# Weights turned in SBUF, one GELU of 512 columns a tile, and results written over the normed rows, in an EMA and mixture-of-experts kernel

### What is the reference?

```python
x = _layernorm(x + silu(ema(x) + x * omega))          # over 128, no scale or shift
logits = x @ router_w.T + router_b
topk_vals, topk_idx = jax.lax.top_k(logits, 2); topk_w = softmax(topk_vals)
for e in range(8):
    cw = jnp.sum(jnp.where(topk_idx == e, topk_w, 0.0), axis=-1)
    y = jax.nn.gelu(x @ w1[e].T + b1[e], approximate=False) @ w2[e].T + b2[e]
    out = out + y * cw[:, None]
x = _layernorm(x + _layernorm_wb(out + x, ln_w, ln_b))
```

### What does the change do?

It has three parts. (1) First weights: `w1` is loaded once from HBM in two halves (into the room of `y_sb`), multiplied by `less` on TensorE, which takes row 127 from the other 127, and moved to SBUF; row 127 then holds the bias, and the turned rows of `x` have ones there. This uses that each normed row has mean 0. Each tile's `w1_now` is copied from that SBUF tensor by DMA. (2) GELU: with the bias inside the matmul, one ScalarE instruction of 512 columns takes the place of four of 128 with a bias each. (3) Results: `result` writes into `x2`, the room of the normed rows, and `o_sb` and its waits are gone. The placing tables are changed too: eight turns of `w1` stand at head blocks 1 to 3, and the turns of `w2` move from blocks 1 to 4 to blocks 4 and 5.

```diff
-WS = FF + FC
+WS = FF
+L = D - 1
-XR, WR, YR, GR, OR = 37, 5, 33, 4, 4
+XR, WR, YR, GR = 36, 5, 33, 4
-TURN = {1: [0, 1], 2: [2, 3], 3: [4, 5], 4: [6, 7]}
+TURN1 = {1: [0, 1], 2: [2, 3, 4], 3: [5, 6, 7]}
+TURN = {4: [0, 1, 2, 3], 5: [4, 5, 6, 7]}
-Y_AT = [53, 53, 53, 54, 57, 59, 59, 62, 62, 62, 66, 66, 66, 68, 69, 69]
-Z_AT = [54, 55, 57, 58, 60, 61, 62, 64, 65, 66, 68, 69]
-R_AT = [58, 59, 60, 61, 63, 64, 66, 67, 68, 70]
-T0_AT = [31, 32, 32, 32, 33, 36, 36, 36]
-O_AT = {0: 59, 1: 60, 2: 62, 3: 65, 4: 67, 5: 67, 6: 67, 7: 67, 8: 67, 9: 69, 10: 70, 11: 70}
-A_AT = [0, 0, 0, 5, 9, 11, 16]
-P_AT = {0: 53, 1: 54, 2: 55, 3: 57, 4: 58, 5: 60, 6: 61, 7: 62, 8: 64, 9: 65, 10: 66, 11: 68, 12: 70, 13: 70}
+Y_AT = [53, 54, 54, 55, 57, 59, 59, 60, 64, 66, 66, 68, 70, 70, 70, 70]
+Z_AT = [54, 56, 57, 59, 61, 62, 64, 66, 67, 68]
+R_AT = [57, 60, 61, 63, 64, 66, 67, 70]
+T0_AT = [29, 30, 31, 31, 33, 33, 34, 36]
+O_AT = {0: 64, 1: 64, 2: 64, 3: 65, 4: 68, 5: 68, 6: 68, 7: 70}
+A_AT = [0, 0, 3, 7, 9, 13, 16]
+P_AT = {0: 53, 1: 54, 2: 56, 3: 57, 4: 58, 5: 60, 6: 62, 7: 63, 8: 65, 9: 66, 10: 68, 11: 69, 12: 70}
...
+            sp.dma_start(w1s[:, halves[0]], w1n[:, halves[0]]).then_inc(w1_in[0], 16)
+            load_x_cols(3)
+            sp.dma_start(w1s[:, halves[1]], w1n[:, halves[1]]).then_inc(w1_in[1], 16)
+            sp.dma_start(w1[L:D, :], b1).then_inc(b1_in, 16)
             for k in range(2):
-                cols = slice(k * E * FF // 2, (k + 1) * E * FF // 2)
-                sp.dma_start(w2s[:, cols], w2n[:, cols]).then_inc(w2_in[k], 16)
-            load_x_cols(3)
+                sp.dma_start(w2s[:, halves[k]], w2n[:, halves[k]]).then_inc(w2_in[k], 16)
...
-                at_least(sp, gt_ready, n - WR + 1)
-                sp.dma_start(w1_now[n % WR][:], w1b[:, bass.ds(own_w, WS)]).then_inc(w1_in[n % WR], 16)
+                if n == 0:
+                    sp.wait_ge(w1_moved, E)
+                    sp.wait_ge(b1_in, 16)
+                at_least(sp, z_ready, n - WR + 1)
+                sp.dma_start(w1_now[n % WR][:], w1[:, bass.ds(own_w, FF)]).then_inc(w1_now_in[n % WR], 16)
...
-                sp.dma_start(out[d * CH:(d + 1) * CH, :].rearrange("(k p) d -> p k d", p=P), o_sb[d % OR][:])\
-                    .then_inc(o_out[d % OR], 16)
+                sp.dma_start(out[d * CH:(d + 1) * CH, :].rearrange("(k p) d -> p k d", p=P), x2[:, 2 * d:2 * d + 2, 0:D])\
+                    .then_inc(o_out, 16)
...
-                at_least(act, o_out[d % OR], 16 * (d // OR))
                 for k in range(2):
-                    last = act.activation(o_sb[d % OR][:, k, :], u[d % 2][:, k, :], ACT.Identity,
+                    last = act.activation(x2[:, 2 * d + k, 0:D], u[d % 2][:, k, :], ACT.Identity,
...
-                for c in range(FC):
-                    cols = slice(c * P, (c + 1) * P)
-                    last = act.activation(gt[n % 2][:, cols], bank_z[n % 2][:, cols], ACT.Gelu,
-                                          bias=w1_now[n % WR][:, FF + c:FF + c + 1])
-                last.then_inc(gt_ready, 1)
+                act.activation(gt[n % 2][:], bank_z[n % 2][:], ACT.Gelu).then_inc(gt_ready, 1)
...
+            def move_w1(e):
+                act.wait_ge(w1_turned, e + 1)
+                act.activation(w1[0:L, all_of(e)], turned(e)[0:L, :], ACT.Copy).then_inc(w1_moved, 1)
...
+            def turn_w1(e):
+
+                pe.wait_ge(w1_in[e // (E // 2)], 16)
+                pe.wait_ge(const, 10)
+                at_least(pe, w1_moved, e - 2)
+                pe.matmul(turned(e)[:], less[:], w1s[:, all_of(e)], start=True, stop=True).then_inc(w1_turned, 1)
```

More of the change, by code:

```diff
@@ L81 @@
 SR = 8
[L85 to L91, removed]
-TURN = {1: [0, 1], 2: [2, 3], 3: [4, 5], 4: [6, 7]}
+S_AT = {7: 0, 8: 3, 9: 5, 10: 10, 11: 14, 12: 15, 13: 19, 14: 23, 15: 23}
+Q_AT = {7: 1, 8: 4, 9: 5, 10: 10, 11: 13, 12: 16, 13: 20, 14: 22, 15: 22}
+H_AT = {9: 0, 10: 2, 11: 7, 12: 8, 13: 13, 14: 14, 15: 17}
+T_AT = {8: 0, 9: 1, 10: 6, 11: 7, 12: 11, 13: 17, 14: 18, 15: 22}
+X_AT = {6: 3, 7: 3, 8: 7, 9: 10, 10: 15, 11: 22, 12: 24, 13: 24, 14: 29, 15: 31}
+G_AT = {5: 3, 6: 11, 7: 19, 8: 22, 9: 26, 10: 32}
+C_AT = {5: 4, 6: 11, 7: 17, 8: 23, 9: 24, 10: 26}
+TURN1 = {1: [0, 1], 2: [2, 3, 4], 3: [5, 6, 7]}
+TURN = {4: [0, 1, 2, 3], 5: [4, 5, 6, 7]}
 HEAD = 7
 WARM0 = 14
-Y_AT = [53, 53, 53, 54, 57, 59, 59, 62, 62, 62, 66, 66, 66, 68, 69, 69]
-Z_AT = [54, 55, 57, 58, 60, 61, 62, 64, 65, 66, 68, 69]
-R_AT = [58, 59, 60, 61, 63, 64, 66, 67, 68, 70]
-T0_AT = [31, 32, 32, 32, 33, 36, 36, 36]
-O_AT = {0: 59, 1: 60, 2: 62, 3: 65, 4: 67, 5: 67, 6: 67, 7: 67, 8: 67, 9: 69, 10: 70, 11: 70}
-A_AT = [0, 0, 0, 5, 9, 11, 16]
-EARLY = {23: [0], 24: [1, 2, 3], 27: [4], 29: [5], 30: [6, 7, 8], 31: [9], 32: [10], 33: [11], 36: [12], 38: [13, 14, 15, 16], 40: [17, 18], 45: [19], 55: [20], 63: [21, 22, 23]}
-P_AT = {0: 53, 1: 54, 2: 55, 3: 57, 4: 58, 5: 60, 6: 61, 7: 62, 8: 64, 9: 65, 10: 66, 11: 68, 12: 70, 13: 70}
+Y_AT = [53, 54, 54, 55, 57, 59, 59, 60, 64, 66, 66, 68, 70, 70, 70, 70]
[4 more added lines that the diff above has]
+A_AT = [0, 0, 3, 7, 9, 13, 16]
+EARLY = {22: [0], 23: [1], 24: [2, 3], 25: [4], 27: [5], 28: [6], 29: [7], 30: [8], 32: [9], 33: [10], 34: [11], 35: [12, 13], 37: [14, 15], 39: [16], 40: [17], 42: [18], 47: [19], 49: [20], 51: [21], 57: [22], 58: [23]}
+P_AT = {0: 53, 1: 54, 2: 56, 3: 57, 4: 58, 5: 60, 6: 62, 7: 63, 8: 65, 9: 66, 10: 68, 11: 69, 12: 70}
 POOL = []
@@ L122, in at_least, with ema_moe_kernel @@
         eng.wait_ge(sem, value)
-def ema_moe_kernel(nc, xT, prm, rows, rwT, w1b, w2n, b2, out):
+def ema_moe_kernel(nc, xT, prm, rows, rwT, w1n, b1, w2n, b2, out):
     xs_dram = nc.dram_tensor("slots_in", [NROWS, W], f32).ap()
@@ L140, in ema_moe_kernel @@
         x2 = xw[0]
-        w2_all = sb("w2", [P, E, WS])
+        w1_all, w2_all = sb("w1", [P, E, WS]), sb("w2", [P, E, WS])
+        w1 = w1_all[:].rearrange("p e f -> p (e f)")
         w2 = w2_all[:].rearrange("p e f -> p (e f)")
@@ L152, in ema_moe_kernel @@
         blank = sb("blank", [P, 2 * E, W])
-        ident, cr = sb("ident", [P, P]), sb("cr", [P, D + E])
+        ident, cr, less = sb("ident", [P, P]), sb("cr", [P, D + E]), sb("less", [P, P])
         centre, rwc = cr[:, 0:D], cr[:, D:D + E]
@@ L194, in ema_moe_kernel @@
         gt = [sb(f"gt{k}", [P, FF]) for k in range(2)]
-        y_sb = [sb(f"y_sb{k}", [P, D]) for k in range(YR)]
+        y_all = sb("y_all", [P, YR, D])
+        y_sb = [y_all[:, k, :] for k in range(YR)]
+        w1s = y_all[:].rearrange("p k d -> p (k d)")
         z, zl, sqz = sb("z", [P, 2, D + 1]), sb("zl", [P, 2, D]), sb("sqz", [P, 2, D + 1])
@@ L200, in ema_moe_kernel @@
         w2s = xb[:].rearrange("p t d -> p (t d)")
-        o_sb = [sb(f"o_sb{k}", [P, 2, D]) for k in range(OR)]
         st_d, ve_d = sb("st_d", [P, 2, 6]), [sb(f"ve_d{k}", [P, 4]) for k in range(2)]
@@ L220, in turned, with all_of @@
             return (bank_z + bank_y)[e % 3]
+        def all_of(e):
+            return slice(e * FF, (e + 1) * FF)
         prm_in, row_in, rw_in, b_in = sem("prm_in"), sem("row_in"), sem("rw_in"), sem("b_in")
@@ L241, in ema_moe_kernel @@
         xs_in = [sem(f"xs_in{k}") for k in range(SR)]
-        w1_in = [sem(f"w1_in{k}") for k in range(WR)]
+        w1_now_in = [sem(f"w1_now_in{k}") for k in range(WR)]
+        w1_in, b1_in = [sem(f"w1_in{k}") for k in range(2)], sem("b1_in")
+        w1_turned, w1_moved = sem("w1_turned"), sem("w1_moved")
         xsT_ready, xT_moved = sem("xsT_ready"), sem("xT_moved")
@@ L250, in ema_moe_kernel @@
         zsq_ready, w2_turned, w2_moved = sem("zsq_ready"), sem("w2_turned"), sem("w2_moved")
-        o_ready, o_out = sem("o_ready"), [sem(f"o_out{k}") for k in range(OR)]
+        o_ready, o_out = sem("o_ready"), sem("o_out")
         block = ctx.enter_context(nc.Block())
@@ L281, in _ @@
             sp.dma_start(bcol[:], b2).then_inc(b_in, 16)
+            halves = [slice(k * E * FF // 2, (k + 1) * E * FF // 2) for k in range(2)]
+            sp.dma_start(w1s[:, halves[0]], w1n[:, halves[0]]).then_inc(w1_in[0], 16)
+            load_x_cols(3)
+            sp.dma_start(w1s[:, halves[1]], w1n[:, halves[1]]).then_inc(w1_in[1], 16)
+            sp.dma_start(w1[L:D, :], b1).then_inc(b1_in, 16)
             for k in range(2):
-                cols = slice(k * E * FF // 2, (k + 1) * E * FF // 2)
-                sp.dma_start(w2s[:, cols], w2n[:, cols]).then_inc(w2_in[k], 16)
-            load_x_cols(3)
+                sp.dma_start(w2s[:, halves[k]], w2n[:, halves[k]]).then_inc(w2_in[k], 16)
             sp.wait_ge(prep, PREP)
@@ L368, in _ @@
                     store_o(d - 2)
-            for k in range(OR):
-                sp.wait_ge(o_out[k], 16 * NCH // OR)
+            sp.wait_ge(o_out, 16 * NCH)
         @block.gpsimd
@@ L382, in _ @@
             pool.memset(power[:], -0.5).then_inc(const, 1)
+            for x in xT_sb:
+                pool.memset(x[:], 1.0).then_inc(const, 1)
```

(28 more changed lines are left out.)

### What does the profiler show before the change?

The page is one execution under the profiler, slowest core; times in us unless marked ns, Lnnn a source line. Parts: engine busy times, 40 slices in busy tenths (PEclk is TensorE's granted clock), DMA queues, the critical chain, the costliest instruction groups (busy, mean ns, idle before and its releaser), DMA issues.

```text
span 248.2 us, 6395 instructions
## 1 busy us (share of the span) xinstructions
PE 192.9 (78%) x1549; PEld 182.3 (73%) x1549; DVE 152.3 (61%) x718; ACT 169.2 (68%) x674; POOL 163.4 (66%) x183
## 2 busy tenths in 40 slices
PE   1996974989999989799878869999899799840000
PEld 1785954889999879799878769999898699730000
DVE  4679899968899998857880000000376768777720
ACT  3253653299998799688775717777879799973420
POOL 7017688677777777877777777776476677685310
PEclk9997996899999999999999979999999799995555
DMA  4913854447786657477777566777985998543110
GB/s 111 347 74 112 212 167 114 129 139 224 173 232 172 189 159 223 134 208 219 187 194 232 152 195 197 212 208 224 303 266 159 266 291 232 183 128 123 42 42 0
DMA packets 37373, 44.52 MB, mean 179 GB/s; under 512 B 5603, under 2 KB 25323, under 8 KB 37083
## 3 DMA queue, kind: packets, MB, share of 16 engines
q1 hardware_dynamic: 33019, 35.21, 51.5%
q0 software_dynamic: 4320, 8.92, 10.0%
HBM read 32.03 MB, written 12.08 MB: 178 GB/s over the span
## 4 chain that ended last, share of the span: by engine, by line
PE 34%; DVE 13%; issue 12%; DMA 12%; POOL 11%; ACT 8%; SPq 4%; POOLq 1%; ACTq 0%; DVEq 0%
PE bank_z L650 13%; PE bank_y L659 13%; DMA xs<-slots_in 5%; DMA x_sb<-in_xT 4%; POOL answers L415 4%; POOL slots_in L406 4%; ACT gt L504 4%; DMA slots_in<-xw,slots 3%; POOL rs_d L435 3%; PE bank_x L642 2%; PE bank_z L628 2%; PE bank_s L608 1%; DVE u L973 1%; ACT sqz L520 1%; DVE h L747 1%
## 5 line engine op out<-in xcount | busy, mean ns | idle before, releaser
L504 ACT ACTIVATE gt<-bank_z,w_now 128x128 f32<-128x128 f32 x284 | 81.6, 380 | 17.4 <-PE bank_z L650 15.0
L415 POOL DMA_INDIRECT answers<-y_sb,xs x71 | 69.8, 983 | 25.7 <-issue 12.6
L650 PE MATMUL bank_z<-xT_sb,w_now 128*128 128x128 f32 x568 | 80.0, 285 | 0.0
L659 PE MATMUL bank_y<-w,gt 128*128 x568 | 78.8, 283 | 1.3 <-ACT gt L504 1.3
L406 POOL DMA_INDIRECT slots_in<-xw,slots x64 | 63.9, 999 | 19.8 <-issue 18.5
L659 PEld LDWEIGHTS bank_y<-w,gt 128*128 128x128 f32 x568 | 70.4, 195 | 3.7 <-issue 2.2
L650 PEld LDWEIGHTS bank_z<-xT_sb,w_now 128*128 128x128 f32 x568 | 70.5, 195 | 0.8
L959 DVE TENSOR_TENSOR z<-yg,xw 128x256 f32<-128x256 f32 x16 | 6.8, 427 | 50.3 <-DMA yg<-answers 47.8
L512 ACT ACTIVATE y_sb<-bank_y,xs 128x128 f32<-128x128 f32 x71 | 28.2, 398 | 8.0 <-PE bank_y L661 8.0
L642 PE MATMUL bank_x<-ident,xs 128*128 128x128 f32 x71 | 20.6, 290 | 13.6 <-DMA xs<-slots_in 9.7
L435 POOL TENSOR_TENSOR rs_d<-ve_d,power 128x4 f32<-128x4 f32 x17 | 19.6, 1152 | 16.5 <-DVE ve_d L993 13.2
(11 more groups left out here) (142 smaller groups left out, 263.3 us busy)
## 6 DMA issues: line engine op xcount, KB each, us to landing
w_now<-in_w1b SPq DMA_DIRECT2D x71, 258.0 KB
xs<-slots_in SPq DMA_DIRECT2D x71, 65.0 KB, 3.0
yg<-answers SPq DMA_DIRECT2D x16, 256.0 KB, 3.9
xb<-in_w2n SPq DMA_DIRECT2D x2, 1024.0 KB, 8.9
out<-o_sb SPq DMA_DIRECT2D x16, 128.0 KB, 2.4
x_sb<-in_xT SPq DMA_DIRECT2D x3, 512.0 KB, 8.9
answers<-y_sb,xs POOLq DMA_INDIRECT x71
slots_in<-xw,slots POOLq DMA_INDIRECT x64, 4.0
```

The source lines that it names most:

```text
L415: pool.indirect_dma_start(out=y_dram, out_offset=bass.IndirectOffsetOnAxis(ap=xs[n % XR][:].bitcast(i32)[:, D:D + 1], axis=0), in_=y_sb[n ...
L504: last = act.activation(gt[n % 2][:, cols], bank_z[n % 2][:, cols], ACT.Gelu, bias=w1_now[n % WR][:, FF + c:FF + c + 1])
L650: last = pe.matmul(bank_z[n % 2][:, cols], w1_now[n % WR][:, cols], xT_sb[n % 3][:], start=True, stop=True)
L659: pe.matmul(yb, gt[n % 2][:, c * P:(c + 1) * P], w2[:, bass.ds(e + c * P, P)], start=(c == 0), stop=False)
```

### How fast was the old version?

| | |
|---|---|
| time, median of 3 runs | 251.4 us (250.95 to 253.78) |
| profiled execution: its own time | 249.92 us |
| its span in the profile | 248.2 us |
| granted TensorE clock, mean | 0.915 |
| busy: PE, ACT, POOL, DVE | 78%, 68%, 66%, 61% |
| HBM read, written | 32.03 MB, 12.08 MB |

### What happened to the run time?

The edit cost 0.86% of the run time.

| | before | after |
|---|---|---|
| time, median | 252.76 us (42 runs) | 253.78 us (42 runs) |
| ratio to before, 95% interval | | 1.0086 [1.0065, 1.0108] |
| profiled execution: its time, its span | 249.92, 248.2 us | 254.85, 253.0 us |

The kernel became 0.9% slower. The first three runs of before had a median of 251.4 us; 42 runs beside those of after give 252.76. The profiled execution of before is at the fast end of its spread and that of after at the slow end of its own, so the two traces lie 4.8 us apart where the medians lie 1.0 us apart. They show where the time goes; its size is taken from the ratios. A few executions in a slower state are in the medians and not in the ratios, so the two can differ by some tenths of a per cent.

A forecast was written before the change was run, and what follows sets the result against it. It took GpSimd's full queue, then the chained results, to bound the kernel: 251.4 - 2.5 (rounds) - 1.5 (waits, HBM traffic) + 2 (head) = 249.4, forecast as 249.2 us, range 243.5 to 254.5.

The forecast's parts named there:

- the weight source: Loading each tile's first weights: 18 MB fewer HBM reads, with fewer ScalarE waits ahead of answers, may return 1 to 2 us.
- The shorter rounds of the closes: Stretch of the 16 chained results: ten or eleven rounds go from 3.74 to about 3.5 us, returning 2.5 us.
- GELU: ScalarE per tile: one instruction of 0.60 us replaces 1.14 us, freeing 38 us, nearly all beside GpSimd's full queue.
- The head: Head blocks before the tiles: eight more turns, 8.5 us of TensorE, mostly absorbed by idle slices; later start costs 1 to 3 us.
- GpSimd's queue as the first chain: From the first scatter: scatters and answers every 1.27 us, busy 15.12 of 20 us; first gather needs 49th answer, near 171 us.
- The slow case that was named: Head and tile loop: packed turns and later-placed closes add 4 us at the head without shorter rounds, giving 255 us.

### Why was the prediction wrong?

The prediction was 249.2 us, 0.9% faster; 0.9% slower was measured (ratio 1.0086, 253.78 us). The time lies in its range, the direction does not fit; "within 1%", where the result fell, had a chance of 0.36. **The main cause: copying each tile's first weights from SBUF instead of HBM raised SyncE's time to issue a tile's two loads from 1.37 to 1.93 us, beside TensorE's 2.0 us a tile, and with the new placing tables that costs about 2%.** With the HBM source put back and all else left, the kernel takes 249.07 us (0.9886 [0.9783, 0.9989] of before); with eight extra bytes loaded per tile on top of that, which bring the pitch to 1.91 us, it takes 254.6 us (1.0107 [1.0068, 1.0146]). By the ends of the intervals the cost of the SBUF source lies between 0.8 and 3.3%.

- **The step that failed: the weight source was entered as a gain.** The sum took off 1.5 us because lighter HBM traffic and fewer ScalarE waits would return 1 to 2 us. HBM reads did fall, from 32.03 to 15.38 MB, and the source changed alone in the kernel before gave nothing (1.0014 [0.9962, 1.0066]); with the new tables it cost about 2%. What the sum did not contain is the engine that issues the loads. Its pitch could be read in the trace before (loads of weights at 143.69 and 145.06 us: 1.37 us). That a source in SBUF would make it 1.93 us was in no row of that trace; that SyncE had only 0.63 us a tile to spare was.
- **The shorter rounds of the closes did not come either.** Each close needs one GpSimd power, and the time from power to power was to fall from 3.74 to about 3.5 us, for 2.5 us. In the profiled execution the ten rounds took (222.55 - 181.21) / 10 = 4.13 us, with one of 7.37. That one held a wait of 2.08 us for a tile's rows and two products at near half speed behind it. The SyncE pitch does not explain all of this: with the HBM source put back the ten rounds still took 3.76 us, and with the large GELU alone in the kernel before 4.16. No kernel with the large GELU came below 3.76. The rounds behind the last tile kept 3.46 to 3.50 us.
- **GELU: right in size and in effect on the whole.** 0.60 us was forecast and 0.595 us measured; it was said that nearly all of the freed time would lie beside GpSimd's full queue, and the large GELU alone measured 0.9994 [0.9941, 1.0047].
- **The head: wrong, in the harmless direction.** One to three microseconds were charged for eight more turns. The last scatter came 0.15 us earlier than before. With all the old tables put back, so that the queue has the same order as before, the first answer came at 54.28 us (54.39 before), and that kernel, with turns, GELU, stores and the SBUF source, measured 1.0 [0.9956, 1.0043]. TensorE, busy 18.4 of the 25 us from 20 to 45 us before, was busy 22.1 of them after, with a granted clock of 1.00 instead of 0.81: its idle time and the faster clock took the turns.
- **GpSimd's queue as the first chain: right up to the 49th answer, which the first gather needs.** Its 15.12 us in 20 is unchanged, and that answer started at 169.48 us (169.34 before). What the forecast did not have is that the gather itself must be issued by SyncE: it went out at 174.77 us, 1.1 us later than before, 0.31 us behind SyncE's own last load. Behind it the 50th answer waited 1.79 us for ScalarE's output and started at 172.22 us (170.95 before).
- **The slow case that was named** was packed turns and later closes, for 255 us. Its time was near; its mechanism was not the one at work: the head was not late, and with the old places of the closes the kernel after still measured 1.0112 [1.0003, 1.0221].

The terms of the sum give 249.4 us; 249.2 was forecast. That the kernel without its SBUF source measured 249.07 us does not confirm that sum, since neither the shorter rounds nor the charge for the head was found in it.

What a page says of it: the Trainium skill, in "Perfetto Trace Analysis", section "What 'DMA-bound' means", names the issuing engine's sequencer as a bound of its own beside the DMA engines, seen as a track solid with DMA slices, whose window is the generation of descriptors and not data movement. The run with eight extra bytes a tile agrees that issue can be the bound: with next to no more data, 0.54 us more of issue a tile took the kernel from 249.07 to 254.6 us. But the track is not solid here: the two loads fill 0.93 (0.49 + 0.44) of each 1.93 us, and the pitch was the measure that told.

Left open: which of the new tables (those of the chunks, of the answers among the scatters, or of the clears) makes the kernel sensitive. Putting the closes' tables back is not enough, and putting all back is. The turns and the stores from the normed rows were not tried alone. How the long pitch becomes 2% at the end is read from one execution of each kernel. Nor was it tried to issue the weights from another engine, or to let TensorE read them from SBUF without any copy.

### What carries over to other kernels?

Before moving a load's source or adding a small load, read the pitch at which the issuing engine goes through one tile where it is not waiting, and set it beside the pitch of the engine that uses the data. When the two are close, the tiles can lose their lead at each gather, store or phase boundary, though no transfer is slow and no average shows it. A retimed schedule and the loads it relies on should be tried apart as well as together: here the kernel with the new tables was 1.1% faster than before with the quick source and 0.9% slower with the slow one, while with the old tables it stayed within 0.4% of before with either.

The Trainium skill says in "Trainium Kernel Development and Optimization", section "Key Constraints", that DMAs from several engines share the same 16 DMA engines, so that issuing from more engines saves only the issue time. Issue time is just what ran short here; no run here shows what that would give.

A wait that stands in the trace after should be looked for in the trace before as well. Here TensorE's wait of 2.08 us at 195.81 us has a twin of 1.99 us at 195.24 us before, and what differs is whether the fifth close's squares ran ahead of it (193.86 us) or behind it (199.20 us).

### What did the runs show of the hardware?

- A load of 128 rows of 2 KB from an SBUF address chosen at run time took SyncE's queue 0.49 us to issue, where the one from HBM took 0.33. The load of the tile's rows behind it, with its HBM source unchanged, went from 0.33 to 0.44 us, and the gap behind that one from 0.52 to 0.80 us: 0.56 us more a tile in all. Every kernel with that source has this pitch (1.92 to 1.94 us), also where only the source was changed.
- That copy moves the same data and lightens the DMA engines, as the kernel becomes slower: with the same 37.18 MB on queue q1, the time of its packets is 45.8% of the span in the kernel after and 53.1% with the HBM source put back.
- A wait of 2.08 us on TensorE was followed by two products at 1.97 and 1.92 us in place of 1.06 and 1.11, at a granted clock of 0.55; with them it cost about twice itself. A wait of 2.11 us at 155.32 us in the same execution was followed by a granted clock of 1.00 (155.30 to 159.00 us), so a wait of this length does not always bring the lower level.
